# AdaLN layer on one core: first score tile in fp32, the sum's first link on VectorE, another step order, 40 fillers

## The edit

The first score tile of each batch is made by two fp32 matmuls of 128 columns, from an unsplit copy of the first 128 columns of t that ScalarE writes beside the high part; VectorE's low part waits for that copy. The first link of the feed-forward sum goes from GpSimd to VectorE. ScalarE, TensorE and VectorE take some items of a step in another order. The second run of matmuls on zeros has 40 instead of 17.

```diff
 # ScalarE
             def modulate(n, b, k):
+                if n == 0 and b > 0:
+                    act.wait_ge(sc_pe, NT * (b - 1) + 1)
...
                 act.activation(t_hi[:, m, :], A[m][:, :], ACT.Copy).then_inc(t_hi_a, 1)
+                if b > 0:
+                    act.wait_ge(sc_pe, NT * (b - 1) + 1)
+                act.activation(t_first[:, m, :], A[m][:, 0:P], ACT.Copy).then_inc(t_first_a, 1)
...
                     round_h(i, 0)
+                if live(i) and i > 0:
+                    modulate(0, i, 1)
                 if live(i - 1):
                     round_pt(i - 1, 1)
                     exps(i - 1, 3)
+                if live(i) and i > 0:
+                    round_h(i, 1)
...
-                elif live(i):
-                    modulate(0, i, 1)
-                    round_h(i, 1)
 # TensorE
-            keep_busy(17)
+            keep_busy(40)
...
-                width = max((i + 1) * P, MIN_N)
                 dst = score_bank(b, i)
-                three(dst[:, 0:width],
-                      [lambda k, w=w: w[:, k, i * P:(i + 1) * P] for w in (t_hi, t_lo)],
-                      [lambda k, w=w: w[:, k, 0:width] for w in (h_hi, h_lo)], range(KD), more=True)
+                width = (i + 1) * P
+                if i == 0:
+                    pe.wait_ge(t_first_a, KD * (b + 1))
+                    for k in range(KD):
+                        pe.matmul(dst[:, 0:P], t_first[:, k, :], h_full[0][:, k, 0:P], start=(k == 0), stop=False)
+                else:
+                    three(dst[:, 0:width],
+                          [lambda k, w=w: w[:, k, i * P:(i + 1) * P] for w in (t_hi, t_lo)],
+                          [lambda k, w=w: w[:, k, 0:width] for w in (h_hi, h_lo)], range(KD), more=True)
...
                     scores(i - 1, 2)
+                    transpose_p(i - 1, 0)
                 if live(i) and i > 0:
                     transpose_x(0, i, 0)
                 if live(i - 1):
-                    transpose_p(i - 1, 0)
                     scores(i - 1, 3)
 # GpSimd
-                if live(i - 2):
-                    partial_sum(i - 2, 0)
 # VectorE
             def low_t(b, m):
                 dve.wait_ge(t_hi_a, KD * b + m + 1)
+                dve.wait_ge(t_first_a, KD * b + m + 1)
...
+                if u == 0:
+                    if b > 0:
+                        dve.wait_ge(acc_d, n)
+                    dve.tensor_scalar(running, half_unit(0), w2h[:, 0:1], b2h[:, 0:1], ALU.mult, ALU.add).then_inc(acc_d, 1)
+                    return
...
+                if live(i - 1):
+                    row_max(i - 1, 2)
                 late(8)
                 if live(i - 1):
-                    row_max(i - 1, 2)
-                late(9)
-                if live(i - 1):
                     low_v(i - 1, 1)
-                late(10)
+                late(9, 10)
...
-                early(1)
+                early(0, 1)
```

More of the change, by code:

```diff
@@ L33, in adaln_layer @@
     NJ = INNER // 2
-    NP = 1
     HS = S // 2
@@ L83, in adaln_layer @@
         relu_bias_h = sb("relu_bias_h", [P, INNER])
-        term = sb("term", [P, HS])
         minus_bias = sb("minus_bias", [P, NJ])
@@ L123, in adaln_layer @@
         t_lo = sb("t_lo", [P, KD, S], fp32r)
+        t_first = sb("t_first", [P, KD, P])
         v_hi = sb("v_hi", [P, NT, D], fp32r)
@@ L181, in adaln_layer @@
         h_hi_a, h_lo_made = sem("h_hi_a"), sem("h_lo_made")
-        t_pe, t_hi_a, t_lo_d = sem("t_pe"), sem("t_hi_a"), sem("t_lo_d")
+        t_pe, t_hi_a, t_lo_d, t_first_a = sem("t_pe"), sem("t_hi_a"), sem("t_lo_d"), sem("t_first_a")
         v_pe, v_hi_a, v_lo_d = sem("v_pe"), sem("v_hi_a"), sem("v_lo_d")
@@ L186, in adaln_layer @@
         rden_d, pv_pe, y_d, x2_p = sem("rden_d"), sem("pv_pe"), sem("y_d"), sem("x2_p")
-        s_pe, relu_a, acc_p, acc_d = sem("s_pe"), sem("relu_a"), sem("acc_p"), sem("acc_d")
+        s_pe, relu_a, acc_d = sem("s_pe"), sem("relu_a"), sem("acc_d")
         wog_p = sem("wog_p")
@@ L373, in add_attention @@
                 pool.tensor_tensor(xs[:, b, q, :], xs[:, b, q, :], y[:, q, :], ALU.add).then_inc(x2_p, 1)
[L375 to L389, removed]
             def set_up_diag(j):
@@ L525, in relus @@
                         done = u if halved(b) else 2 * u + 1
[L526 to L529, removed]
+                        act.wait_ge(acc_d, INNER * (b - 1) + done + 1)
                     if halved(b):
@@ L809, in output_halves @@
                 else:
-                    pe.wait_ge(acc_d, (INNER - NP) * (b + 1))
+                    pe.wait_ge(acc_d, INNER * (b + 1))
                 pe.wait_ge(h_full_a[1], KD * (b + 2))
@@ L826, in output @@
                 if h == 0:
-                    pe.wait_ge(acc_d, (INNER - NP) * b + NJ)
+                    pe.wait_ge(acc_d, INNER * b + NJ)
                     pe.wait_ge(wog_p, b + 1)
@@ L1045, in accumulate_halves @@
             def accumulate_halves(b, u):
[L1046 to L1051, removed]
-                running = expand_bank(b, 1)[:, 0:HS]
-                part = acc[b % 2][:, 0:HS]
-                dve.scalar_tensor_tensor(part if u == INNER - 1 else running, half_unit(u), w2h[:, u:u + 1],
-                                         part if u == NP else running, ALU.mult, ALU.add).then_inc(acc_d, 1)
+                n = INNER * b + u
+                dve.wait_ge(relu_a, n + 1)
+                running = expand_bank(b, 1)[:, 0:HS]
+                if u == 0:
[3 more added lines that the diff above has]
+                    return
+                dve.wait_ge(acc_d, n)
+                if u == INNER - 1 and b >= 2:
+                    dve.wait_ge(o_pe, b - 1)
+                dve.scalar_tensor_tensor(acc[b % 2][:, 0:HS] if u == INNER - 1 else running, half_unit(u), w2h[:, u:u + 1],
+                                         running, ALU.mult, ALU.add).then_inc(acc_d, 1)
             def accumulate(b, j):
-                n = (INNER - NP) * b + j
+                n = INNER * b + j
                 dve.wait_ge(relu_a, INNER * b + j + 1)
```

## The program it belongs to

```python
mod = (_silu(c) @ wmod).reshape(8, 6, 1, -1)
sa, ca, ga, sb, cb, gb = (mod[:, n] for n in range(6))
ga, gb = (sign(g) * max(abs(g), 0.25) for g in (ga, gb))
h = layernorm(x) * (1 + ca) + sa                       # x: 8 x 512 x 256
q, k, v = h @ WQ, h @ WK, h @ WV
scores = q @ k.T / sqrt(256), causal mask, softmax     # 512 x 512 per batch
x = x + ga * (attention @ v)
h = layernorm(x) * (1 + cb) + sb
s = h @ Win + bin_                                     # 64 values m per token
g = (relu(s[..., None] * W1 + b1) * W2).sum(-1) + b2   # 16 terms per m
x = x + gb * (g @ Wout + bout)
```

## Baseline

| | before |
|---|---|
| median of 3 runs | 198.35 us (196.4, 198.41, 198.35) |
| profiled execution | 197.45 us |
| its span | 195.2 us |
| TensorE busy | 182.9 us, 94% |
| VectorE busy | 158.5 us, 81% |
| ScalarE busy | 137.0 us, 70% |
| GpSimd busy | 109.3 us, 56% |
| chain that ended last | TensorE 69%, ScalarE 9%, VectorE 8%, GpSimd 5% |
| granted clock, mean | 0.991 |

### Profiler output for the unedited kernel

How to read it: one execution, slowest core, us unless ns; L and a number is a source line. 1 busy time by engine, 2 the same in 40 slices (tenths; PEclk the granted TensorE clock), 3 DMA queues, 4 the chain that set the end, 5 groups by cost and what they waited for, 6 DMA issues and landing times.

```text
span 195.2 us, 3995 instructions
## 1 busy us (share of the span) xinstructions
PE 182.9 (94%) x1261; PEld 155.3 (80%) x1261; DVE 158.5 (81%) x451; ACT 137.0 (70%) x289; POOL 109.3 (56%) x148
## 2 busy tenths in 40 slices
PE   8899999989899989998999899989998999895993
PEld 7898988978599859985898589867987698864581
DVE  1528557986589989899898989798989589999974
ACT  2083474148799969797879787987799687739640
POOL 7435524856666785677748592867575322657000
PEclk9979999999999999999999999999999999999999
DMA  6980357034500003300110002000300030003005
GB/s 190 299 259 7 85 168 305 2 112 131 196 2 0 2 3 115 100 3 0 65 46 3 0 18 92 0 2 0 111 2 0 3 107 2 0 0 107 4 27 188
DMA packets 12999, 13.45 MB, mean 69 GB/s; under 512 B 2570, under 2 KB 12202, under 8 KB 12850
## 3 DMA queue, kind: packets, MB, share of 16 engines
q1 hardware_dynamic: 11716, 11.90, 18.5%
q10 hardware_dynamic: 1264, 1.32, 2.2%
HBM read 8.98 MB, written 4.23 MB: 68 GB/s over the span
## 4 chain that ended last, share of the span: by engine, by line
PE 69%; ACT 9%; DVE 8%; POOL 5%; issue 4%; DMA 3%; ACTq 1%; DVEq 0%
PE A L654 8%; PE A L656 6%; PE A L655 6%; PE B L654 5%; PE B L655 5%; PE B L656 5%; PE C L654 4%; PE A L714 4%; POOL h_lo L363 4%; PE C L655 4%; PE C L656 4%; PE D L796 3%; PE C L771 3%; PE B L821 3%; PE D L699 3%
## 5 line engine op out<-in xcount | busy, mean ns | idle before, releaser
L531 ACT ACTIVATE relu<-D,relu_bias_h,w1h 128x256 f32<-128x256 f32 x96 | 46.2, 590 | 2.6 <-PE D L796 2.6
L1054 DVE SCALAR_TENSOR_TENSOR D<-relu,w2h,D 128x256 f32<-128x256 f32 x78 | 37.3, 479 | 1.1 <-issue 0.4
L373 POOL TENSOR_TENSOR xs<-xs,y 128x512 f32<-128x512 f32 x15 | 19.3, 1287 | 25.5 <-DVE y L1042 25.5
L348 POOL TENSOR_SCALAR xn<-xs,negmean,rstd 128x256 f32<-128x256 f32 x58 | 32.1, 569 | 2.5 <-issue 2.2
L363 POOL TENSOR_TENSOR h_lo<-h_full,h_hi 128x512 fp32r<-128x512 f32 x16 | 20.5, 1282 | 20.5 <-ACT h_hi L487 20.4
L980 DVE BATCH_NORM_STATS2 stat<-xs 128x6 f32<-128x256 f32 x60 | 22.2, 414 | 3.9 <-DMA xs<-L_attn_x 2.6
L340 POOL TENSOR_TENSOR rstd<-veps,minus_half 128x4 f32<-128x4 f32 x15 | 15.4, 1026 | 17.2 <-DVE veps L992 17.1
L654 PE MATMUL C<-v_hi,pt_lo 128*128 128x256 f32 x80 | 23.8, 298 | 0.5 <-DVE pt_lo L1022 0.3
L656 PE MATMUL C<-v_hi,pt_hi 128*128 128x256 f32 x80 | 22.4, 280 | 0.0
L655 PE MATMUL C<-v_lo,pt_hi 128*128 128x256 f32 x80 | 22.4, 280 | 0.0
L1016 DVE TENSOR_REDUCE negmax<-B 128x1 f32<-128x128 f32 (+3 forms) x31 | 14.9, 483 | 9.2 <-PE B L753 9.2
(11 more groups left out here) (176 smaller groups left out, 503.2 us busy)
## 6 DMA issues: line engine op xcount, KB each, us to landing
xs<-L_attn_x SPq DMA_DIRECT2D x7, 512.0 KB, 3.5
out<-xs SPq DMA_DIRECT2D x14, 256.0 KB, 2.1
gates<-gate_scratch SPq DMA_DIRECT2D x1, 1792.0 KB, 9.5
wmod_sb<-L_wmod SPq DMA_DIRECT2D x2, 256.0 KB, 4.5
wmod_sb<-L_wmod ACTq DMA_DIRECT2D x2, 256.0 KB, 4.5
wmod_sb<-L_wmod SPq DMA_DIRECT2D x1, 512.0 KB, 7.8
xs<-L_attn_x SPq DMA_DIRECT2D x1, 256.0 KB, 2.7
xs<-L_attn_x ACTq DMA_DIRECT2D x1, 256.0 KB, 3.8
```

The source lines that it names most:

```text
L348: pool.tensor_scalar(xn[n][:, i, :], xs[:, b, i, :], negmean[n][:, i:i + 1], rstd[n][:, i:i + 1], ALU.add, ALU.mult).then_inc(xn_p[n], 1)
L373: pool.tensor_tensor(xs[:, b, q, :], xs[:, b, q, :], y[:, q, :], ALU.add).then_inc(x2_p, 1)
L531: act.activation(half_unit(u), expand_bank(b, 0)[:, 0:HS], ACT.Relu, bias=relu_bias_h[:, u:u + 1], scale=w1h[:, u:u + 1]).then_inc(relu_a, 1)
L1054: dve.scalar_tensor_tensor(part if u == INNER - 1 else running, half_unit(u), w2h[:, u:u + 1], part if u == NP else running, ALU.mult, ALU ...
```

## On the chip

Faster: a run takes 2.8% less time than it did.

The changed kernel takes 192.18 us (median of 4 runs, 191.96 to 192.64) against 198.38 us before (196.4 to 199.61): a ratio of 0.9723, 95% interval 0.965 to 0.9796. By the medians that is 6.2 us less, where 2.2 us had been forecast. The ratio compares the means of the fast runs and so leaves out the slow one of 199.61 us, which is why it gives 5.5 us and not 6.2.

What follows compares the result with a forecast made beforehand. The prediction took TensorE, busy 94% of the span, to bound the kernel. It summed -2.0 us for the tile and -0.5 us for the start, with 0.3 us given back, to -2.2 us: 196.1 us, range 194.0 to 198.4.

Steps and rivals of the forecast that it cites:

- The first score tile: TensorE, each batch: two fp32 matmuls at 0.46 us replace six taking 0.72 us, saving about 2.0 us over eight batches.
- The first link of the feed-forward sum: VectorE, each step: it gains 0.5 us of work but no longer waits for GpSimd.
- The new order: Order of work in a step: it roughly evens out and h_lo hardly moves; no size given.
- The copy of t: ScalarE, twice a batch: costs some 0.35 us, where it idles 0.57 us waiting for TensorE.
- The 23 added matmuls on zeros (fillers): TensorE, start: modulation about 0.8 us later, but if the idle gap closes the clock stays up, netting 0.5 us saved.
- New waits on p_lo: Waits on VectorE's low part of the transposed probabilities: they give back 0.3 us of the saving.

## Review

### Why the prediction was wrong

The forecast was 196.1 us (194.0 to 198.4), and the time was 192.18 us. The direction held, the size didn't: 2.2 us were forecast off, and 6.2 us came off. The main cause of what was missed is the new order of work on ScalarE, which took 0.40 us off every step: put into the kernel before by itself it took off 2.6 us, and taken out of the changed kernel by itself it cost 2.8 us, out of 4.0 us that the forecast fell short. The period below is the time from one step of the pipeline to the next; it went from 20.41 to 19.78 us.

**The new order was said to even out roughly, with h_lo, the low part of h that GpSimd makes for TensorE's projection, hardly moving. This step failed.** The prediction gives no sum for it. The lengths of ScalarE's items are the same in both orders, but in the traces two spots among them are lost in the old order. The item that rounds the second part of the transposed probabilities had to wait for its transposes, while the second modulation, whose operand was ready or nearly so, stood behind it: 0.24 us. And the rounding of h stood straight behind the modulation that it reads and started only at its end, where an item that doesn't read it starts before its end: 0.15 us. From the third exponential (384 columns) to the rounding of the second half of h it took 4.27 us before and 3.88 us after, with the same items between. TensorE had been waiting 0.57 us in each step at the end of just this chain (ScalarE's rounding of h, GpSimd's low part, TensorE's projection), so the 0.4 us came off the period in full: with ScalarE's new order alone the kernel before made its second h_lo every 20.01 us in place of 20.42 us. With the old order put back on ScalarE alone the changed kernel took 195.01 us, 2.8 us more, and its period was 20.14 us against 19.78. With the new order alone the kernel before took 195.47 us against 198.05 us (ratio 0.9883, interval 0.9772 to 0.9994).

The Trainium skill, in "ScalarE: Activation LUTs", section "What ACT_TABLE_LOAD costs", states that back-to-back activations overlap by about 93 ns. The trace agrees for independent ones: a modulation that starts at 103.42 us and takes 0.76 us is followed by the next item at 104.08, an overlap of 0.10 us; in the kernel before the dependent item at 107.98 starts 0.03 us after the end of the modulation at 107.17 (0.78 us), and has none.

**The first score tile was forecast at -2.0 us. This held.** An estimate of 0.46 us for two fp32 matmuls of 128 columns stood against 0.72 us for six fp32r matmuls of 256 columns; the trace has 0.44 us. The changed kernel with the old tile took 193.9 us, 1.7 us more, and its period was 20.05 us, 0.27 us more. So the tile's time reached the end, as forecast. The copy of t, priced at 0.35 us, took 0.27 us each, and cost nothing that shows: tile and copy together moved the period by 0.27 us, the tile alone by 0.28 us on TensorE. The idle time of 0.57 us named for it stands ahead of the high part and not behind it; what shrank behind it was ScalarE's wait ahead of the rounding of v, from 1.22 to 0.80 us.

**The 23 added matmuls on zeros (fillers) were to close an idle gap of 0.72 us on TensorE at the start, keep the granted clock up and bring 0.5 us. The clock stayed up, and the term was mis-sized.** The delay of 0.8 us was right (the modulation starts 0.82 us later). With the fillers the clock was 1.00 from 4 to 19 us in each trace; that the gap alone makes it fall did not hold, as said below. But the gain was read from one profiled execution of 197.45 us, while the median of the kernel was 0.9 us above it: the fall of the clock varies from run to run, and in half of its twenty later runs the mean clock was 0.979 to 0.983, against 0.991 in the profiled one. With 40 fillers alone the kernel before took 196.56 us against 198.05 us (ratio 0.9931, interval 0.9893 to 0.9969), and with 17 fillers the changed kernel took 193.97 us against 192.18: 1.5 to 1.8 us, the second from four runs each with overlapping ranges. The scatter said so beforehand: 2 us between runs of one kernel, beside a granted clock below 1.0 at the start.

**New waits on p_lo, VectorE's low part of the transposed probabilities, were forecast to give back 0.3 us. About that size held.** TensorE now idles 0.24 us for it in five steps, 1.2 us in all, but what the orders of TensorE and VectorE and the link add to the period is 0.04 us (20.05 us with the old tile in the changed kernel, 20.01 us in the kernel before with ScalarE's order alone). The rest of the wait seems to have taken the place of the one for h_lo further on in the step, which is shorter in the changed kernel (0.40 us on the weight load against 0.52 us); this was not tested by itself.

**The first link of the feed-forward sum on VectorE was taken as neutral, its 0.5 us of work against a wait for GpSimd that ends. This held.** VectorE had waited some 0.55 us per step for GpSimd. With the link put back on GpSimd the changed kernel took 192.59 us with a period of 19.77 us, so that wait was off the path.

The sum in retrospect, by what each part cost when it alone was undone: 1.7 for the tile, 2.8 for ScalarE's order, 1.8 for the fillers and 0.4 for the link, 6.7 us, against 6.2 us measured. The last term lies within the scatter of its runs (192.18 to 193.42 against 191.96 to 192.64). The sum is no closer than that: these kernels ran later than the changed kernel, when the kernel before took 198.82 us and not 198.38. By the ratios to the kernel before at that time (0.979 for the tile undone, 0.9846 for ScalarE's order, 0.978 for the fillers, 0.9727 for the link, beside 0.9723 with all parts in) the four parts come to an estimated 1.3, 2.4, 1.1 and 0.1 us, 5.0 against 5.5 us. ScalarE's order is the largest either way.

### What to carry to other kernels

When a change reorders an engine's work, don't go by the lengths of the items, which stay the same: write down the starts along the chain that feeds the bottleneck's wait, and look for items that start late for want of an operand and for pairs where one reads the one before. A wait of the bottleneck in each period (here 0.57 us) names the chain on which every tenth counts; a wait of equal size on another engine may count for nothing, so undo it before it is given the credit. And when runs of one kernel scatter by 1%, look for what differs between them before taking the gain of a fix from a single profile.

### What the runs showed that was not expected

The fall of the granted clock at the start isn't decided by the gap alone. An execution of the changed kernel with 17 matmuls on zeros (fillers) idled 1.72 us before the modulation and kept a clock of 1.0 through the start, while the kernel before idled 0.72 us and ran at 0.50 of the full clock from 9 to 12 us. The same program gave 192.14, 193.13, 194.81 and 194.87 us with clocks of 1.0, 0.987, 0.98 and 0.981. What else decides it stays open. With 40 fillers the first projection started 0.5 us later than in that execution (15.02 us instead of 14.51), yet the fastest run with 40 took 191.96 us, and the 1 to 3 us of the other three are gone. Two other kernels with 40 fillers still idled 0.36 and 0.42 us before the modulation and kept 1.00. The Trainium skill says of the clock, in "TensorE: Matmul & The Clock Gate", section "What's actually happening", that the throttled state is the default, that activity releases it, and that the number of slow matmuls of one and the same kernel varies from run to run. These four runs show such a variation in the mean clock, 0.98 to 1.0; their slow matmuls were not counted. In the profiled kernels the clock was 1.00 from the first microsecond and fell only later.

A mean clock below 1.0 isn't always paid for: with 40 fillers and ScalarE's old order two runs had 0.991 and spans of 193.2 and 193.3 us, and one with 1.0 had 193.2 us. Where the slow stretch lay in them is not on record. In the profiled run of that kernel, with 0.998, it lay where it costs nothing, at the very end, long after the last matmuls, which started at 189.13 us (granted clock third from the right):

```profile
192.00:193.00 1.00, 0.00 (x0) 0.00 (x0) 0.00 (x0) 0.00 (x0) 0.00 (x0) 0.64 0.13 44
```
